# The sixth high part of the expert weights, moved behind tile 1's probabilities on ScalarE, and its low part moved back on GpSimd

### What does this kernel compute?

```python
def _L1_xattn_ref(x_q, x_kv, W_q, W_kv, W_proj):
    q = x_q @ W_q
    kv = x_kv @ W_kv
    k, v = jnp.split(kv, 2, axis=2)
    ...
    attn = jnp.einsum('bhqd,bhkd->bhqk', q, k) / SCALE
    attn = jax.nn.softmax(attn, axis=-1)
    y = jnp.einsum('bhqk,bhkd->bhqd', attn, v)
    ...
    return y @ W_proj

def _L1_ffn_ref(x, router_w, router_b, expert_w, expert_b):
    logits = jnp.einsum('bsd,ed->bse', x, router_w) + router_b
    probs = jax.nn.softmax(logits, axis=-1)
    weights = jnp.max(probs, axis=-1)
    top1 = jnp.argmax(probs, axis=-1)
    y_all = jnp.einsum('bsd,eod->bseo', x, expert_w) + expert_b
    y = jnp.take_along_axis(y_all, top1[:, :, None, None], axis=2)[:, :, 0, :]
    return y * weights[:, :, None]
...
x = x + jnp.tanh(g_xattn[1]) * _L1_xattn_ref(_layernorm(x, axis=-1), ctx_1024, L1_xattn_W_q, L1_xattn_W_kv, L1_xattn_W_proj)
x = x + jnp.tanh(g_ffn[1]) * _L1_ffn_ref(_layernorm(x, axis=-1), L1_ffn_router_w, L1_ffn_router_b, L1_ffn_expert_w, L1_ffn_expert_b)
```

### Which lines change?

On ScalarE, `expert_high(5)` moves from ahead of tile 1's exponentials to behind its last turned probabilities. On GpSimd, `expert_scale(5)` moves behind `carry_mean` of tile 1, `gate_rstd` of expert tile 0 comes right behind its `root`, and `expert_low(5)` follows it, ahead of `expert_scale(6)`. Nothing is added or removed.

```diff
             probs_turned(A1[0], 2)
             max_turned(A1[1])
-            expert_high(5)
             soft(A1[1], 0)
             soft(A1[1], 1)
             probs_turned(A1[1], 0)
             heads_turned(A1[0])
             probs_turned(A1[1], 1)
             probs_turned(A1[1], 2)
+            expert_high(5)
             expert_turned(EX[0])
             expert_base(EX[0])
             expert_high(6)
...
             root(A1[1].rstd, A1[1].var_eps, minus_half, A1[1].s_stats, 7, A1[1].s_rstd)
             expert_scale(4)
-            expert_scale(5)
             centre_out_weights(1, 1)
             expert_low(3)
             expert_low(4)
+            carry_mean(A1[1])
+            expert_scale(5)
+            root(EX[0].rstd, EX[0].var_eps, minus_half, EX[0].s_stats, 3, EX[0].s_rstd)
+            gate_rstd(EX[0])
             expert_low(5)
-            carry_mean(A1[1])
-            root(EX[0].rstd, EX[0].var_eps, minus_half, EX[0].s_stats, 3, EX[0].s_rstd)
             expert_scale(6)
-            gate_rstd(EX[0])
             expert_scale(7)
             expert_low(6)
             expert_low(7)
```

### What did one profiled run look like?

The page is one execution under the profiler, slowest core; times in us unless marked ns, Lnnn a source line. Parts: engine busy times, 40 slices in busy tenths (PEclk is TensorE's granted clock), DMA queues, the critical chain, the costliest instruction groups (busy, mean ns, idle before and its releaser), DMA issues.

```text
span 69.7 us, 1536 instructions; the slowest of 8 cores (69.0 to 69.7 us)
## 1 busy us (share of the span) xinstructions
PE 60.9 (87%) x538; PEld 38.9 (56%) x538; DVE 53.8 (77%) x165; ACT 45.5 (65%) x109; POOL 35.6 (51%) x63
## 2 busy tenths in 40 slices
PE   4999899747999999999689997999898999999930
PEld 2438664636586865523577756567774564454710
DVE  4083585708999899989999959279399999999960
ACT  0703427499999999899997989999965615210000
POOL 5940000000929946896703899994997679300000
PEclk9999999999999999999999999999999999999999
DMA  0979999999999940000000000000000000000022
GB/s 0 149 201 255 246 287 338 324 315 310 325 338 348 310 164 19 9 0 0 0 0 0 5 0 9 0 0 0 0 0 0 9 0 0 0 0 0 5 75 75
DMA packets 2880, 7.18 MB, mean 103 GB/s; under 512 B 686, under 2 KB 1846, under 8 KB 2232
## 3 DMA queue, kind: packets, MB, share of 16 engines
q1 hardware_dynamic: 2724, 7.05, 33.6%
q10 hardware_dynamic: 148, 0.03, 0.2%
HBM read 6.82 MB, written 0.26 MB: 101 GB/s over the span
## 4 chain that ended last, share of the span: by engine, by line
PE 36%; ACT 24%; DMA 13%; DVE 10%; issue 7%; SPq 5%; DVEq 0%
DMA w<-w 13%; PE bank L642 6%; DVE e_acc L1363 6%; ACT a0t_probsT L804 6%; ACT w_r L856 5%; PE bank L542 4%; PE bank L428 3%; PE bank L456 3%; ACT a0t_probs L830 3%; PE bank L600 3%; PE bank L506 3%; ACT f_hid L897 3%; PE bank L592 2%; PE bank L473 2%; ACT L931 2%
## 5 line engine op out<-in xcount | busy, mean ns | idle before, releaser
L1584 POOL TENSOR_TENSOR ew_low<-ew,ew_high 128x512 f16<-128x512 f32 x8 | 9.1, 1157 | 0.2
L1549 POOL TENSOR_TENSOR a0t_rstd<-a0t_var_eps,minus_half 128x1 f32<-128x1 f32 x2 | 1.1, 558 | 13.1 <-DVE a0t_var_eps L1093 13.1
L1129 DVE TENSOR_TENSOR a0t_probsT<-bank,a0t_probsT 128x512 f16<-128x512 f32 (+1 forms) x12 | 6.6, 595 | 1.0 <-ACT a0t_probsT L804 0.8
L1363 DVE SCALAR_TENSOR_TENSOR e_acc<-bank,e_mix_w,e_acc 128x256 f32<-128x256 f32 x14 | 6.5, 480 | 0.3
L1578 POOL TENSOR_SCALAR ew<-ew 128x512 f32<-128x512 f32 x8 | 4.9, 618 | 2.3 <-ACT ew_high L804 1.9
L1592 POOL TENSOR_SCALAR w_r<-w,w_inv 128x512 f32<-128x512 f32 x8 | 5.4, 692 | 1.3 <-DVE w_inv L1174 1.3
L804 ACT ACTIVATE a0t_probsT<-bank 128x512 f16<-128x512 f32 (+1 forms) x12 | 5.7, 522 | 0.2
L506 PE MATMUL bank<-first,a0t_probs 128*128 128x128 f32 x40 | 5.6, 280 | 0.2 <-ACT a0t_probs L830 0.2
L864 ACT ACTIVATE w_t<-w_r,minus_magic 128x512 bf16<-128x512 f32 x8 | 5.4, 715 | 0.0
L663 PE MATMUL bank<-warm 128*64 128x512 bf16 x10 | 4.4, 610 | 0.9 <-DVE warm L1116 0.9
L1122 DVE TENSOR_REDUCE a0t_row_max<-bank 128x8 f32<-128x616 f32 (+1 forms) x3 | 2.9, 1011 | 2.6 <-PE bank L473 2.6
(11 more groups left out here) (198 smaller groups left out, 163.9 us busy)
## 6 DMA issues: line engine op xcount, KB each, us to landing
w<-w SPq DMA_DIRECT2D x2, 1024.0 KB, 10.7
ew<-experts SPq DMA_DIRECT2D x2, 1024.0 KB, 16.9
layer_sb<-layer SPq DMA_DIRECT2D x1, 1024.0 KB, 14.7
first<-pack_a SPq DMA_DIRECT2D x1, 333.0 KB, 4.2
x_in<-x SPq DMA_DIRECT2D x2, 128.0 KB, 3.8
wq_sb<-wq SPq DMA_DIRECT2D x2, 128.0 KB, 4.8
wv_sb<-wv SPq DMA_DIRECT2D x1, 256.0 KB, 5.4
wo_sb<-wo SPq DMA_DIRECT2D x1, 256.0 KB, 6.6
```

The source lines that it names most:

```text
L1129: V.tensor_tensor(a.probsT[1][:, 4 * b:4 * b + n, :].rearrange("p c s -> p (c s)"), a.bank(b)[:, 0:n * P], a.probsT[0][:, 4 * b:4 * b + n, ...
L1363: V.scalar_tensor_tensor(e.acc[step % 2][:, :], e.expert_psum(n), e.mix_w[:, n:n + 1], before[:, :], ALU.mult, ALU.add).then_inc(e.s_acc, 1)
L1584: G.tensor_tensor(ew_low[:, c, 2 * g:2 * g + 2, :].rearrange("p e n -> p (e n)"), ew[:, c, 2 * g:2 * g + 2, :].rearrange("p e n -> p (e n) ...
```

### How long did it take before?

| | |
|---|---|
| time, median of 3 | 72.04 us (71.81 to 72.09) |
| profiled execution's own time | 71.56 us |
| its span, slowest core | 69.7 us (cores: 69.0 to 69.7) |
| TensorE matmuls busy | 60.9 us, 87% |
| VectorE busy | 53.8 us, 77% |
| ScalarE busy | 45.5 us, 65% |
| GpSimd busy | 35.6 us, 51% |
| one `expert_high` on ScalarE | 621 ns mean |
| one `expert_scale` on GpSimd | 618 ns mean |
| one `expert_low` on GpSimd | 1157 ns mean |

### Did it help?

Run time went up by 1.3%.

The changed kernel took 73.03 us against 71.95 us (medians of 20 executions each). Without the executions of either kernel that fell into a slower state, the ratio is 1.013, with a 95% interval of 1.0096 to 1.0164. The changed kernel is slower by about 0.9 us (0.013 x 71.95).

A forecast was written before the change was run, and what follows sets the result against it. The chain ran through TensorE's subtraction, ScalarE's exponentials, TensorE's expert products and, from about 60 us, an always busy VectorE. With 0.05 to 0.1 us off and about 0.1 us on, it forecast 72.04 us, range 71.80 to 72.25 us.

The forecast's parts named there:

- taking the high part from in front of the exponentials: ScalarE, tile 1's exponentials: starting at about 48.34 plus a 0.05 us handoff instead of 48.46 gains 0.05 to 0.1 us.
- high part 5 is free in its new place on ScalarE: ScalarE, behind tile 1's last turned probabilities: the high part falls into 1.46 us of idle time and costs nothing.
- low part 5 is free in its new place on GpSimd: GpSimd, behind expert tile 0's gate: made at about 54.6 to 55.8, first read at 57.84, so it costs nothing.
- The sum: Whole kernel: 0.05 to 0.1 us off and about 0.1 us on, so no change, 72.04 us.
- the second root slips by 0.25 us and the logits by 0.1 us: GpSimd, then VectorE: second root begins near 59.4 instead of 59.15; tile 1's logits slip about 0.1 us from 59.90.
- the strongest way to a slower kernel: Tail set by VectorE: second root a full 0.4 us later, giving 72.45 us; chance of slower 0.13.

### Why was the prediction wrong?

**The cause.** The changed kernel is 1.3% slower because low part 5 and the two scalings behind it now run on GpSimd while VectorE picks tile 0's expert, and each of VectorE's comparisons with two inputs in SBUF stands still until the GpSimd instruction beside it ends. `e_tie`, `e_chosen` and `e_mix_w`, 128x8 elements each, went from 0.23, 0.21 and 0.22 us to 0.81, 0.47 and 0.56 us. That is 1.18 us on VectorE; tile 1's `x_out`, behind them in its order, came 1.03 us later, and tile 1's logits 0.86 us later (8.68 instead of 7.82 us behind tile 0's `x_out`, within 0.01 us on every core). The rest was taken up by slack between the engines: before, TensorE came to tile 1's `x_out` 0.77 us after that step had started, after the change 0.53 us. From the logits on VectorE works without a break, for 7.65 us in both kernels, and the time grew by about 0.9 us (0.013 x 71.95). When only one tensor input of `e_tie` and of `e_chosen` was taken from PSUM, with all orders kept, they fell to 0.22 and 0.20 us and the distance from tile 0's `x_out` to tile 1's logits to 8.11 us. With low part 5 left out and GpSimd's old order at that place that distance was 7.82 us.

The Trainium skill says it in "SBUF — State Buffer", section "SBUF: two separate sides": VectorE and GpSimd share one pair of SBUF ports under an exclusive lock held for a whole instruction, and a VectorE instruction with two SBUF inputs needs it only against a GpSimd instruction that reads SBUF. The traces here agree: `e_tie` ended at 56.47, within 0.01 us of low part 5; with one input in PSUM it took 0.22 us; and under a memset of 1.17 us, which reads nothing, it took 0.23 us.

**Point by point.**

1. *That taking the high part from in front of the exponentials gives 0.05 to 0.1 us.* That most of it would not pay was right: ScalarE's 0.61 us lay under TensorE's subtraction of the maxima. The size was not: it gave 0.00 us. The exponentials started 0.47 us behind the first of the four matmuls both times, and after the change they waited 0.53 us for TensorE. The estimate took half of the matmuls' 0.70 us and a handoff of 0.05 us, 0.40 us in all, where 0.47 us passes.
2. *That high part 5 is free in its new place on ScalarE.* Right: 0.63 us in an idle stretch, with 0.94 us of it left. With ScalarE's part undone and GpSimd's kept, the distance stayed at 8.68 us.
3. *That low part 5 is free in its new place on GpSimd because it is first read 2 us later.* This is the step that failed. The estimate of its time was good (1.16 us, starting just behind the gate), and it was ready long before its reader (it ended at 56.46, TensorE read it from 59.41 on). But only its own reader was asked, not what VectorE does meanwhile. What stood in its place is the hold: the three comparisons took 1.84 us instead of 0.66 us, which came to 0.86 us at the logits. The sum had no term for it.
4. *That the second root slips by 0.25 us and the logits by 0.1 us.* Too small. The root starts 0.48 us later relative to tile 0's `x_out` (7.55 instead of 7.07 us). Of the 0.23 us that were missing, 0.17 us is scaling 7, which was itself held (0.79 instead of 0.62 us), and the rest are the starts between the steps: the six instructions of 4.97 us left 0.16 us for them up to 59.4, where 0.05 us for each would be 0.30 us, and 0.22 us passed. The late root does not decide the changed kernel, where it ends 0.58 us before the logits start. It shows where the comparisons are freed: with the two inputs in PSUM, or with a memset in low part 5's place, the logits wait 0.22 or 0.23 us for this root and come 0.29 or 0.30 us later than before, where 0.1 us was expected.
5. *That the strongest way to a slower kernel is a second root 0.4 us late, with 72.45 us.* The root did come 0.48 us late, but the time went to 73.03 us through another mechanism, outside the range of 71.80 to 72.25 us.

The trace of before held the hint. There GpSimd idled 0.76 us ahead of scaling 7, and `e_chosen` and `e_mix_w` ran in that gap. A gap on an engine off the chain was taken for free room.

### What carries over to other kernels?

Before moving work into an idle stretch of GpSimd, list what VectorE runs beside it: instructions with two SBUF inputs, however small, can each cost the rest of a GpSimd instruction that reads SBUF (up to 0.97 us here, 1.19 instead of 0.22), and a chain of small ones can pay again and again. Large GpSimd subtractions and scalings belong beside VectorE work that reads PSUM, such as the expert sums here, which took 0.48 us with a low part running and without. Where both must overlap, one operand in PSUM frees VectorE, as `e_tie` showed (0.81 to 0.22 us).

### What did the runs show of the hardware?

- The hold lasts until the GpSimd instruction ends, however small the held one is: a comparison of 128x8 elements took 1.14 us beside a subtraction of 1.16 us in the kernel before with one more subtraction.
- It can multiply. That one subtraction of 1.16 us put tile 1's logits 2.04 us later (9.86 instead of 7.82 us), because each release fell together with the start of GpSimd's next instruction.
- It is not only instructions with two inputs. The centring of 128x256 in f32, one tensor input and a column of means, took 0.77 us instead of 0.34 us when scaling 7 started with it at 56.17; when it came first, in the changed kernel, the scaling that began beside it lasted 0.79 us instead of 0.62 us. A step on 128x1 with the same operation (`e_weight`) was not held: in the changed kernel it ran from 58.48 in 0.21 us, in the middle of the low part that had begun at 58.11.
- Recorded starts do not tell which of the two engines is held when they lie close together. The centring recorded 0.03 us ahead of scaling 7 (57.22 and 57.25) was not held; `e_mix_w` recorded 0.01 us ahead of a low part (56.86 and 56.87) was, and took 1.19 us.
